# Line passes: one filler matmul of 448 columns a step in place of two of 512 and 128

## The chip, the cores and the metric

The kernel runs as one program on the 8 cores of one Trainium2 chip, each core with four of the 32 images. The metric is the device time in microseconds of the slowest core. An engine is called here by its short name: PE is TensorE (PEld its weight loads), DVE is VectorE, ACT is ScalarE, POOL is GpSimd, SP is SyncE.

## What is computed

The input is a float32 tensor of 32 images, 32 channels and 56 by 56 pixels. Four residual layers follow one another; ahead of each the activations are normalised per image and channel.

```python
x = x + _L0_conv_ref(_gn(x), ...)   # rank-4 mixture of 3x3 convolutions
x = x + _L1_conv_ref(_gn(x), ...)   # two state-space scans over the pixels
x = x + _L2_conv_ref(_gn(x), ...)   # 5x5 depthwise convolution
x = x + _L3_conv_ref(_gn(x), ...)   # spatial passes
```

The change lies in the last layer. It runs over the rows of the image downward, then upward, and then over the columns to the right and to the left; each line takes in the line before it:

```python
def step(carry, s):
    new = s + jax.nn.relu(conv1d(carry, w, b))   # 9 taps, 32 -> 32 channels
    return (new, new)
_, out = lax.scan(step, slices[0], slices[1:])
```

## The kernel before, in words

The first three layers fill the time up to about 940 us. The last layer is `part_spatial`. Its tile `ROWS_T` (and, for the columns, `COLS_T`) holds the whole activation of a core: 128 partitions are 4 quarters of a line times 32 channels, and each line has 56 values per partition (`STEP`, 14 blocks times 4 images). A pass is a chain of lines that can't be reordered. There are four passes, listed in `PASSES`, of 55, 54, 55 and 54 lines, 218 in all (below, line n is the n-th of them, from 1). The passes 1 and 2 write `ROWS_T`, 3 and 4 write `COLS_T`.

For line n the engines do this:

- PE (L1833) multiplies the line before by the 9-tap weights, in three bands (the same block of columns, the neighbour to the left, the neighbour to the right), each as two halves of 64 output rows: 6 float32 matmuls of 56 or 52 columns, of which the trace shows 12 records. They accumulate on top of what is already in the bank `CV[n % 2]`. The first of them waits for line n-1 (`s_line`).
- PE (L1794, `put_slice`) then starts the sum of line n+1 in the other bank: an identity matmul of `BIASED`, the line's own value plus bias, again in two halves (4 records). It waits for ACT's `s_pre`.
- PE (L1782, `keep_warm`) then issues the filler matmuls of the step: they multiply a tile of zeros, `warm`, in bf16 with the full 128 by 128 array and write to a bank `IDLE` that nobody reads. No semaphore hangs on them. `WARM_WIDTHS` lists their columns.
- DVE (L1983) takes the maximum of the bank and the line, writes the line, and raises `s_line`.

The order on PE is the order of the code, written out by hand: for each line the convolution, the slice for the next line, the fillers. The convolution of the next line stands behind the fillers.

```python
if n > 1:
    pe.wait_ge(s_line, n - 1)
...
if k < steps:
    put_slice(p, k + 1)
elif p < 3:
    put_slice(p + 1, 1)
for width in WARM_WIDTHS:
    keep_warm(1, width)
```

Other fillers, which `WARM_X3`, `WARM_ROWS` and a `keep_warm(12)` between the row and column passes set, are all of 512 columns.

ACT has its own work beside the passes. It adds the bias to the lines of a pass (L1882), and it turns finished lines: rows into columns after pass 2 (L1897, `turn_piece`), columns into the output's layout after pass 4 (L1909, `out_piece`). Both are cut into four groups (`TURN_GROUPS`), the third of which, (2, 6), can begin when 47 lines of the pass are done; seven or eight lines are then still to come. The last group, (0, 2), waits for the end of the pass, and DVE takes half of it. POOL adds the residual to each group of the output (L1775), DVE to the last one (L1996), and one store ends the kernel.

Of the kernel before, what the change touches and what calls it, by code (L numbers as in the profile page):

```python
# [1639 lines left out]

TURN_GROUPS = ((10, 14), (6, 10), (2, 6), (0, 2))

WARM_WIDTHS = (512, 128)
WARM_X3 = 24
WARM_ROWS = 12

# [3 lines left out]
def part_spatial(nc, I, X2, R, bank, fixed, projection, depthwise, out):  # L1650
# [6 lines left out]
    with ExitStack() as ctx:  # L1657
# [91 lines left out]
        with nc.Block() as block:  # L1749
# [28 lines left out]
            def _(pe):  # L1778
                def keep_warm(n, width=512):

                    for _ in range(n):
                        nc.tensor.matmul(IDLE[:, 0:width], warm[:, 0:P], warm[:, 0:width], start=True, stop=True)  # L1782

                def put_slice(p, k):

                    if p == 2 and k == 1:
                        keep_warm(12)
                        pe.wait_ge(s_turn, len(PIECES) * (len(TURN_GROUPS) - 1) + HALF_PIECES)
                        pe.wait_ge(s_turn2, HALF_PIECES)
                    at = (PASSES[p][1] + k * PASSES[p][2]) * STEP  # L1790
                    n = BASE[p] + k
                    pe.wait_ge(s_pre, n)
                    for m0 in range(0, P, HALF_M):
                        nc.tensor.matmul(CV[n % 2][m0:m0 + HALF_M, 0:STEP], eye[:, m0:m0 + HALF_M],  # L1794
                                         BIASED[:, p % 2, at:at + STEP], start=True, stop=False)
# [27 lines left out]
                for p, (buf, first, way, steps) in enumerate(PASSES):  # L1823
                    for k in range(1, steps + 1):
# [15 lines left out]
# [4 lines that stand above are left out]
# [288 lines left out]
```

## Time and profile before

| what | value |
|---|---|
| median of 3 runs | 1206.76 us (1206.04 to 1207.78) |
| the profiled execution | 1207.18 us |
| its span on the slowest core (core 6) | 1205.3 us |
| spans of the eight cores | 1195.0 to 1205.3 us |
| PE busy | 859.6 us (71%) |
| DVE busy | 849.2 us (70%) |
| ACT busy | 775.5 us (64%) |
| POOL busy | 718.3 us (60%) |
| line 1 to line 218 on DVE | 974.3 to 1191.9 us |

The busy shares are averages over stages that have nothing in common; the stage of the line passes is the last fifth of the span. Ends of matmuls are modelled in the trace, starts are recorded, so starts are what to compare.

### The profile page before, as it was taken

The numbers are of one execution on the slowest core, as the hardware profiler recorded it, in microseconds if no ns is written. First come the engines' busy times: TensorE is split into PE (matmuls) and PEld (weight loads), VectorE is DVE, ScalarE is ACT, GpSimd is POOL, SyncE is SP. The second block draws the span as 40 slices with busy tenths as digits, with TensorE's granted clock in tenths as the row PEclk, the third lists the DMA queues.
The fourth block names the chain that finished last, engine by engine and source line by source line (L and its number), as shares of the span: only waits on it lengthen the run. The fifth ranks groups of instructions, "written<-read, shape, count | busy, mean of one in ns | idle before, by whom it ended". The sixth has DMA issues, their size and how long they took to land. (4 is left out here: it accounts for less than half of the span.)

```text
span 1205.3 us, 19677 instructions; the slowest of 8 cores (1195.0 to 1205.3 us)
## 1 busy us (share of the span) xinstructions
PE 859.6 (71%) x6951; PEld 358.9 (30%) x6951; DVE 849.2 (70%) x941; ACT 775.5 (64%) x1710; POOL 718.3 (60%) x466
## 2 busy tenths in 40 slices
PE   0998656655666666666665666676667789999995
PEld 0443211211122112212211221122122356666663
DVE  4252159899999999999999999999998732222222
ACT  1256668777777877786787767777854186653265
POOL 5100159899998988898889888988997200000001
PEclk9989758787788888888887787788878989999998
DMA  7700186786777777667768666777772000000001
GB/s 168 145 1 1 48 192 149 161 185 157 161 163 164 162 165 156 151 157 165 157 138 190 149 147 150 167 155 157 154 163 62 23 2 2 2 2 3 2 2 55
DMA packets 45302, 136.63 MB, mean 113 GB/s; under 512 B 12728, under 2 KB 18738, under 8 KB 44946
## 3 DMA queue, kind: packets, MB, share of 16 engines
q1 hardware_dynamic: 45202, 135.36, 50.3%
q8 instruction: 55, 0.90, 0.3%
q14 instruction: 45, 0.37, 0.1%
HBM read 107.81 MB, written 16.11 MB: 103 GB/s over the span
## 5 line engine op out<-in xcount | busy, mean ns | idle before, releaser
L703 POOL TENSOR_TENSOR a_arena<-a_arena 128x896 f32<-128x896 f32 x223 | 435.4, 1965 | 69.4 <-PE k_bank L861 33.0
L1157 DVE TENSOR_TENSOR_SCAN a_arena<-k_pair,a_arena 128x898 f32<-128x898 f32 x224 | 447.2, 2012 | 8.4 <-ACT k_pair L1038 7.9
L1038 ACT ACTIVATE k_pair<-a_arena,a_a_neg 128x448 f32<-128x448 f32 x448 | 264.8, 623 | 89.7 <-DVE a_arena L1157 82.9
L847 PE MATMUL k_bank<-a_B,a_sel 96*128 96x448 bf16 x224 | 94.6, 422 | 227.4 <-DVE a_arena L1143 170.4
L1143 DVE TENSOR_TENSOR a_arena<-k_bank,a_arena 128x896 f32<-128x896 f32 x140 | 150.8, 1077 | 46.5 <-PE k_bank L847 26.3
L1220 POOL TENSOR_TENSOR a_arena<-a_BS,a_arena 128x896 f32<-128x896 f32 x84 | 150.4, 1791 | 15.2 <-issue 7.0
L1775 POOL TENSOR_TENSOR d_OUT<-d_OUT,d_X3BC 128x896 f32<-128x896 f32 x3 | 6.3, 2086 | 237.9 <-ACT d_OUT L1909 237.9
L861 PE MATMUL k_bank<-a_arena,k_ksel 128*32 128x448 f32 x896 | 130.4, 663 | 2.4 <-DVE a_arena L703 1.6
L847 PEld LDWEIGHTS k_bank<-a_B,a_sel 96*128 96x128 bf16 x224 | 23.5, 105 | 316.6 <-DVE a_arena L1143 203.3
L1782 PE MATMUL k_bank<-d_warm 128*128 128x512 bf16 x484 | 109.4, 315 | 0.0
L247 PE MATMUL k_bank<-a_arena 96*128 96x448 f32 x168 | 70.9, 579 | 29.1 <-DMA a_arena<-a_arena 29.1
L1455 PE MATMUL k_bank<-k_X,k_w_d 64*64 64x208 f32 (+7 forms) x414 | 84.4, 380 | 0.0
L1983 DVE TENSOR_TENSOR d_ROWS_T<-k_pair,d_ROWS_T 128x56 f32<-128x56 f32 x109 | 23.6, 216 | 86.2 <-PE k_pair L1833 86.2
L1983 DVE TENSOR_TENSOR d_COLS_T<-k_pair,d_COLS_T 128x56 f32<-128x56 f32 x109 | 23.6, 216 | 85.6 <-PE k_pair L1833 85.6
L312 ACT ACTIVATE k_X<-a_XH 32x112 f32<-32x112 f32 x112 | 45.3, 404 | 58.2 <-DVE a_XH L357 55.6
L1012 ACT ACTIVATE a_BS<-k_bank 128x448 f32<-128x448 f32 x84 | 45.3, 539 | 48.7 <-PE k_bank L847 48.7
L1794 PE MATMUL k_pair<-d_BIASED,d_eye 128*64 128x56 f32 x872 | 63.4, 224 | 1.6 <-ACT d_BIASED L1882 1.6
L1833 PE MATMUL k_pair<-d_COLS_T,d_wr 128*64 128x52 f32 (+1 forms) x1308 | 60.9, 228 | 0.0
L1833 PE MATMUL k_pair<-d_ROWS_T,d_wr 128*64 128x52 f32 (+1 forms) x1308 | 60.9, 228 | 0.0
L797 PE MATMUL k_bank<-a_arena,a_w_dtp 128*128 128x448 f32 x56 | 51.8, 1028 | 6.4 <-DVE a_arena L1109 6.4
L352 DVE TENSOR_TENSOR a_arena<-k_bank,a_arena 128x448 f32<-128x448 f32 x28 | 17.4, 624 | 54.7 <-PE k_bank L247 54.6
L1833 PEld LDWEIGHTS k_pair<-d_COLS_T,d_wr 128*64 128x64 f32 x1308 | 46.9, 137 | 28.8 <-DVE d_COLS_T L1983 28.5
(195 smaller groups left out, 1457.3 us busy)
## 6 DMA issues: line engine op xcount, KB each, us to landing
a_arena<-dd_scratch SPq DMA_DIRECT2D x112, 448.0 KB, 7.9
a_arena<-c_scratch SPq DMA_DIRECT2D x224, 224.0 KB, 5.7
dd_scratch<-a_arena SPq DMA_DIRECT2D x28, 448.0 KB, 2.6
a_arena<-a_XH SPq DMA_DIRECT2D x112, 56.0 KB, 7.7
a_arena<-a_arena SPq DMA_DIRECT2D x12, 232.0 KB, 11.6
a_arena<-a_arena SPq DMA_DIRECT2D x12, 174.0 KB, 15.0
a_arena<-cw_scratch SPq DMA_DIRECT2D x4, 392.0 KB, 6.4
c_scratch<-a_CR SPq DMA_DIRECT2D x28, 56.0 KB, 7.4
```

The source lines that it names most:

```text
L247: ins = nc.tensor.matmul(CV[u % 3][:, 0:CHW], wconv[:, kw, :], stv[:, i, c * ROWS:(c + 1) * ROWS, kw:kw + W], start=(kw == 0), stop=(kw == 2))
L703: eng.tensor_tensor(HC[:, gu % 4, :, :], HS[:, gu % UNITS_M, :, 1:], CS[:, g % C_SLOTS, gu % HALF_UNITS, :].unsqueeze(1).to_broadcast([P, ...
L847: nc.tensor.matmul(BK[:, 0:T], sel[:, u, :], B3[:, k % 2, :], start=True, stop=True).then_inc(s_bsp, 1)
L861: ins = nc.tensor.matmul(Y[C * q:C * (q + 1), 0:T], ssum[:, :], HC[:, gu % 4, q % DG, :], start=False, stop=(pair % NG == NG - 1))
L1038: ins = nc.scalar.activation(decays(gu, dg), DDB[:, k % 2, br * DG + dg, 0, :], ACT.Exp, scale=a_neg[:, a:a + 1])
L1143: nc.vector.tensor_tensor(DB[:, gu % DB_SLOTS, :, 1:], BK[:, 0:T].unsqueeze(1).to_broadcast([P, DG, T]), DDB[:, k % 2, br * DG:(br + 1) * ...
L1157: nc.vector.tensor_tensor_scan(h, pairs[gu % 2][:, DA_AT:DA_AT + DG * T1], b, 0.0, ALU.mult, ALU.add).then_inc(s_scan, 1)
L1220: nc.gpsimd.tensor_tensor(DB[:, gu % DB_SLOTS, :, 1:], row.unsqueeze(1).to_broadcast([P, DG, T]), DDB[:, k % 2, br * DG:(br + 1) * DG, 1, ...
L1455: ins = nc.tensor.matmul(to[:, :, w0 * B:w1 * B], w_d[src, t, dst], rhs[:, :, (w0 + band) * B:(w1 + band) * B], start=(n == 0), stop=(n == ...
L1782: nc.tensor.matmul(IDLE[:, 0:width], warm[:, 0:P], warm[:, 0:width], start=True, stop=True)
L1794: nc.tensor.matmul(CV[n % 2][m0:m0 + HALF_M, 0:STEP], eye[:, m0:m0 + HALF_M], BIASED[:, p % 2, at:at + STEP], start=True, stop=False)
L1833: ins = nc.tensor.matmul(CV[n % 2][m0:m0 + HALF_M, lo * B:hi * B], w, buf[:, at + (lo + band) * B:at + (hi + band) * B], start=False, stop ...
```

## The change

The table of filler widths has one entry in place of two. It is read only in the loop over the lines.

```diff
-WARM_WIDTHS = (512, 128)
+WARM_WIDTHS = (448,)
 WARM_X3 = 24
 WARM_ROWS = 12
```

On PE, in the middle of pass 1, the order before is this (a row is one group of equal matmuls; k_pair holds the banks of the sums, k_bank the bank `IDLE`, d_wr the weights):

```order
844 L1833 MATMUL k_pair<-d_ROWS_T,d_wr 64x56 x2
845 L1833 MATMUL k_pair<-d_ROWS_T,d_wr 64x52 x4
846 L1794 MATMUL k_pair<-d_BIASED,d_eye 64x56 x2
847 L1782 MATMUL k_bank<-d_warm 128x512
848 L1782 MATMUL k_bank<-d_warm 128x128
849 L1833 MATMUL k_pair<-d_ROWS_T,d_wr 64x56 x2
```

One step there is six convolution matmuls, two for the next slice and two fillers. With the change the same place reads:

```order
844 L1833 MATMUL k_pair<-d_ROWS_T,d_wr 64x56 x2
845 L1833 MATMUL k_pair<-d_ROWS_T,d_wr 64x52 x4
846 L1794 MATMUL k_pair<-d_BIASED,d_eye 64x56 x2
847 L1782 MATMUL k_bank<-d_warm 128x448
848 L1833 MATMUL k_pair<-d_ROWS_T,d_wr 64x56 x2
```

Only the two filler rows became one; PE has 1697 such rows in place of 1915, 218 fewer, one for each line. The orders of DVE, ACT, POOL and SP are the same as before.

## Rows read from the trace of the kernel before

**Rows 1.** The page: span, and the 40 slices of PE and of its clock.

```profile
span 1205.3 us, 19677 instructions; the slowest of 8 cores (1195.0 to 1205.3 us)
...
PE   0998656655666666666665666676667789999995
...
PEclk9989758787788888888887787788878989999998
```

**Rows 2.** Chain that ended last, 976 to 1080 us, by line.

```profile
by line: PE k_pair L1833 49.5%; PE k_bank L1782 38.4%; PE k_pair L1794 12.2%
```

**Rows 3.** Line L1983, the DVE part of a line: first and last start, idle time.

```profile
L1983 DVE TENSOR_TENSOR d_ROWS_T<-k_pair,d_ROWS_T x109: 215/216/218, 974.3 to 1080.8; 128x56 f32<-128x56 f32 x109
L1983 DVE TENSOR_TENSOR d_COLS_T<-k_pair,d_COLS_T x109: 215/216/218, 1085.4 to 1191.9; 128x56 f32<-128x56 f32 x109
...
  PE k_pair L1833: 171.8, 218
```

**Rows 4.** Timeline of one step: start us, length us, engine, line, operation [idle before].

```profile
1012.12 0.43 PEld L1833 LDWEIGHTS k_pair<-d_ROWS_T,d_wr 128*64 128x64 f32 x12 [0.26 <-DVE d_ROWS_T L1983]
1012.12 0.56 PE L1833 MATMUL k_pair<-d_ROWS_T,d_wr 128*64 128x56 f32 x12
1012.46 0.20 PEld L1794 LDWEIGHTS k_pair<-d_BIASED,d_eye 128*64 128x64 f32 x4
...
1012.73 0.11 PEld L1782 LDWEIGHTS k_bank<-d_warm 128*128 128x128 bf16 x2
1012.73 0.45 PE L1782 MATMUL k_bank<-d_warm 128*128 128x512 bf16 x2
1012.75 0.21 DVE L1983 TENSOR_TENSOR d_ROWS_T<-k_pair,d_ROWS_T 128x56 f32<-128x56 f32 x1 [0.77 <-PE k_pair L1833]
```

**Rows 5.** The end of that step: the second filler alone, then the next convolution.

```profile
1012.96 0.22 PE L1782 MATMUL k_bank<-d_warm 128*128 128x128 bf16 x1
1013.11 0.20 PEld L1833 LDWEIGHTS k_pair<-d_ROWS_T,d_wr 128*64 128x64 f32 x4 [0.26 <-DVE d_ROWS_T L1983]
```

**Rows 6.** Line 1: fillers, DVE (late here, idle 2.99 us) and the convolution of line 2.

```profile
974.25 0.45 PE L1782 MATMUL k_bank<-d_warm 128*128 128x512 bf16 x2
974.31 0.22 DVE L1983 TENSOR_TENSOR d_ROWS_T<-k_pair,d_ROWS_T 128x56 f32<-128x56 f32 x1 [2.99 <-PE k_pair L1833]
...
974.48 0.22 PE L1782 MATMUL k_bank<-d_warm 128*128 128x128 bf16 x1
974.63 0.20 PEld L1833 LDWEIGHTS k_pair<-d_ROWS_T,d_wr 128*64 128x64 f32 x4 [0.26 <-DVE d_ROWS_T L1983]
```

**Rows 7.** Timeline elsewhere: an idle PE that waits for DVE, two places.

```profile
834.48 1.07 DVE L1143 TENSOR_TENSOR a_arena<-k_bank,a_arena 128x896 f32<-128x896 f32 x1
...
835.61 0.10 PEld L847 LDWEIGHTS k_bank<-a_B,a_sel 96*128 96x128 bf16 x1 [5.36 <-DVE a_arena L1143]
...
941.84 0.95 DVE L1917 BATCH_NORM_AGGREGATE d_mv<-k_bst 128x2 f32<-128x42 f32 x4 [1.34 <-PEq L1579]
...
942.84 0.16 PEld L1804 LDWEIGHTS k_pair<-d_mv,k_ksel 128*32 128x32 f32 x8 [1.78 <-DVE d_mv L1917]
```

**Rows 8.** Timeline between the row and column passes, PE: fillers in a row, then line 110.

```profile
1080.69 2.76 PE L1782 MATMUL k_bank<-d_warm 128*128 128x512 bf16 x12
1084.11 0.33 PE L1794 MATMUL k_pair<-d_BIASED,d_eye 128*64 128x56 f32 x4 [0.65 <-ACT d_BIASED L1882]
1084.37 0.45 PE L1782 MATMUL k_bank<-d_warm 128*128 128x512 bf16 x2
1084.74 0.33 PE L1833 MATMUL k_pair<-d_COLS_T,d_wr 128*64 128x56 f32 x4
```

**Rows 9.** Timeline of ACT at the end of pass 2 and at the end of pass 4.

```profile
1074.18 6.56 ACT L1897 ACTIVATE d_COLS_T<-d_ROWS_T 32x224 f32<-32x224 f32 x16 [9.23 <-DVE d_ROWS_T L1983]
1081.08 2.51 ACT L1897 ACTIVATE d_COLS_T<-d_ROWS_T 32x112 f32<-32x112 f32 x8 [0.34 <-DVE d_ROWS_T L1983]
...
1185.28 13.43 ACT L1909 ACTIVATE d_OUT<-d_COLS_T 32x224 f32<-32x224 f32 x24 [5.67 <-DVE d_COLS_T L1983]
```

**Rows 10.** Windows: length, busy time (and instructions) of PE, PEld, DVE, ACT, POOL; granted PE clock; DMA.

```profile
790.00:800.00 10.00, 8.25 (x47) 2.75 (x41) 8.89 (x6) 7.45 (x17) 7.93 (x5) 1.00 0.69 148
800.00:807.00 7.00, 1.21 (x3) 0.31 (x3) 7.00 (x7) 5.05 (x11) 6.67 (x5) 0.55 0.59 126
...
822.00:830.00 8.00, 5.52 (x28) 2.00 (x24) 6.89 (x5) 5.81 (x14) 6.63 (x5) 1.00 0.75 172
...
976.00:1078.00 102.00, 102.00 (x1865) 68.36 (x1862) 22.40 (x104) 66.04 (x155) 0.00 (x0) 1.00 0.01 3
```

**Rows 11.** Timeline in the scans, PE: the same group of matmuls at either clock.

```profile
797.55 0.96 PE L861 MATMUL k_bank<-a_arena,k_ksel 128*32 128x448 f32 x8
...
807.20 1.72 PE L861 MATMUL k_bank<-a_arena,k_ksel 128*32 128x448 f32 x8
```

## The prediction

> **What bounds the kernel now.** I read the page first: the last fifth of the span has PE at 9 tenths and its clock at 9 or more [rows 1]. Then the chain that ended last, over the middle of the row passes: it holds nothing but PE, and 38.4% of it is L1782, the fillers [rows 2]. That alone proves little, because ends of matmuls are modelled and a filler seems busy beyond its work. So I looked for which of two routes from one line to the next really ends last. Both begin behind the convolution of a line. Route A goes through DVE: it takes the maximum, raises the semaphore, and PE may load the next weights. Route B is PE's own order: the fillers must have gone through before the next convolution can start.
>
> The length of a step comes from line L1983: 108 intervals from 974.3 to 1080.8 us, and again from 1085.4 to 1191.9, which is 0.986 us each time [rows 3]. The timeline of one step shows where it goes. The convolution starts at 1012.12, the first filler at 1012.73, DVE at 1012.75 for 0.21 or 0.22, so it is done at about 1012.97 [rows 4]; the second filler starts at 1012.96 and the next convolution's weight load at 1013.11 [rows 5]. The load thus comes 0.14 behind DVE's end and 0.15 behind the start of the second filler.
>
> Which of the two holds it? Two sets of rows say the filler does. The first is line 1, where DVE starts late: 974.31, done at 974.53. The next load is at 974.63, only 0.10 after DVE's end, and again 0.15 after the second filler (974.48) [rows 6]. So DVE's signal needs 0.10 us at most. The second set is places where PE is idle and waits for DVE alone: 834.48 + 1.07 = 835.55 against a load at 835.61, and 941.84 + 0.95 = 942.79 against 942.84 [rows 7]. There the signal takes 0.05 to 0.06. In a normal step the load comes 0.14 after DVE, so about 0.08 us of every step is waiting for fillers. Route B ends last.
>
> **The change, part by part.** It removes 218 fillers of 128 columns and shortens 218 from 512 to 448. Nothing else moves.
>
> Route B now: the second filler starts 0.23 after the first (1012.73 to 1012.96), the load another 0.15 later [rows 4, 5], 0.38 together; line 110 confirms 0.37 (1084.37 to 1084.74) [rows 8]. Twelve fillers of 512 in a row take 2.76, of which the last one's modelled end is about 0.38, so (2.76 - 0.38) / 11 = 0.216 per filler, 0.42 ns a column [rows 8]. Against that the first filler of a step costs about 0.01 more (0.23 in place of 0.216, and I take 0.226), and the second's 0.15 is 0.054 of columns plus 0.094 until a load for another shape of matmul gets in. A single filler of 448 should then take 0.01 + 0.189 + 0.094 = 0.293. Saved: 0.375 - 0.293 = 0.082 us.
>
> Route A after it: DVE starts 0.02 behind the filler, lasts 0.216 and signals in 0.055, which is 0.291. The two routes come out level, within the 0.01 to which I read the rows. The gain of a step is therefore 0.08 by either route, and I take **0.082 us**. The bounds: at worst the signal needs the full 0.10 of line 1 [rows 6] and the gain is 0.04; at best it needs 0.05 and the 448 filler costs nothing beside, and the gain is 0.09. I take the value near the upper end because 0.05 to 0.06 stands at two unrelated places, and 0.10 only where the filler held PE as well.
>
> The weight load of the removed filler is worth nothing by itself: both filler loads run within 0.11 us, side by side with the first filler [rows 4].
>
> Here the Trainium skill speaks against the change. First the row: the load of the next convolution comes 0.15 after the start of a 128-column filler [rows 5]. TensorE: Matmul & The Clock Gate, section Back-to-back issue gap, puts the spacing behind a matmul of N columns at N / 2.4 + 2.5 ns, which for 512 and 128 would be 0.27 us, so the fillers would be over before DVE's signal at 0.29, and this change would be worth nothing. The row disagrees by 0.09 us, and the constant 0.15 of line 1 and the normal step does too; I go by the rows.
>
> **How many steps count.** The end is set by ACT, not by line 218: its last 24 output pieces run without a gap from 1185.28, for 13.43 us [rows 9], and began on line 211 (1185.4 + 101 x 0.986 = 1185.0 is its DVE part). Lines 212 to 218 gain nothing. At the end of pass 2 ACT is nearly late too: its third group starts at 1074.18 upon line 102 and takes 6.56 us, the last group starts at 1081.08, after 0.34 us of idle time [rows 9]. Seven faster steps would bring line 109 by 0.57 us; only 0.34 of that can be used, and then ACT is what is late.
>
> The sum: line 1 to 2, where DVE is late, gives 0.04; lines 2 to 102 are 100 steps, 8.20; lines 102 to 109 give 0.34; the fillers ahead of line 110's convolution stand on the path as well (1084.37 to 1084.74 with no DVE between [rows 8]) and give 0.08; lines 110 to 211 are 101 steps, 8.28. Together **16.9 us**. ACT's other groups and the bias adds have cover: ACT idles 9.23 us before that third group and 5.67 before the output's [rows 9], against 16 x 0.082 = 1.3 us that it loses.
>
> The profiled execution took 1207.18 us, 0.4 above the median of 1206.76. Its own time would become 1190.3, the median 1189.9.
>
> **The rivals.**
>
> *The clock falls (slower).* The fillers keep PE active, and they lose 192 of 640 columns. In the scans the clock does fall: from 800 to 807 us PE is busy 1.21 us of 7 and the granted clock is 0.55, its level of 1.2 GHz for most of it [rows 10]. TensorE: Matmul & The Clock Gate, section Part 1: The HAM clock gate, says that the share of pulses let through follows how busy PE was recently, so fewer filler columns push the wrong way. The price: the same group of 8 matmuls takes 0.96 us at full and 1.72 us at half clock, a factor of 1.79 [rows 11]. A step of 0.904 is nearly all PE's, so it would take 1.62, 0.71 more. It decides once 0.082 / 0.71, or 12 in 100 steps, run at the low level. At 27 in 100 steps (a granted clock of about 0.8, as in the middle slices [rows 1]) it costs 209 x 0.27 x 0.71 = 40 us: about 1230. Against it: the clock was 1.00 over 790 to 800 and 822 to 830 us with PE busy 8.25 of 10 and 5.52 of 8 us, while in the passes it is busy throughout [rows 10]. After the change the longest stretch without a stream is a small part of one step of 0.9 us; where the clock fell PE had been idle for microseconds.
>
> *The fillers were hidden anyway (no change).* Then DVE's signal really takes 0.14 in this place, say because a wait in a full queue is answered later than in an empty one. Time 1206.8. Against it stands line 1 with 0.10.
>
> *The signal takes 0.10 (a smaller gain).* Then 202 steps give 0.04 each, some 8 us: about 1198.5. Only the lack of an unhindered case in this stage speaks for it.
>
> *PE is still late.* If the 448 filler costs more than its columns tell (a fixed price for any filler, say 0.03 more), the gain is 0.05 a step: 1196 or so.
>
> **How the numbers follow.** The forecast, 1188.5 to 1192, has 0.79. The smaller gains have 0.11 together, no change 0.04, the lower clock 0.06. The lower end of the range is the best signal (0.09 a step, 18.4 us, and the spread of the runs): 1187.5. The upper end takes in the dearer filler: 1196. What a measurement can tell from no change here is about 0.2%, 2.4 us. Faster by more than that: 0.79 + 0.11 = 0.90. Within it: 0.04. Slower: 0.06.
>
> **What would show it.** Right: L1983 starts some 0.904 us apart, from 974.3 to about 1072 and over as long a stretch for the columns; the convolution's load comes 0.05 to 0.06 behind DVE's end and 0.29 behind the filler's start; the clock stays 1.00 in the passes; ACT's idle time before its last group at the end of pass 2 is gone, and the turn starts 0.2 us late; its last 24 pieces still take 13.4 us. Wrong: a step that stays near 0.986 (hidden fillers), one of 0.94 (slow signal or dear filler: which of them, the distances to DVE and to the filler tell), or a granted clock under 1.00 anywhere between 976 us and the end of the passes.

## The result and the profile after

| | before | one filler of 448 |
|---|---|---|
| median | 1206.49 us | 1190.43 us |
| runs | 1206.04 to 1207.78 (4) | 1188.04 to 1192.71 (4) |
| profiled execution | 1207.18 us | 1191.45 us |
| its span, slowest core | 1205.3 us | 1189.7 us |
| first DVE line to the end of the span | 231.0 us | 214.0 us |

The ratio of the times is 0.9858, with a 95% interval of 0.983 to 0.9885: faster by 1.2 to 1.7%. The forecast was 1189.9. In whole times the gain is 1206.49 - 1190.43 = 16.1 us. But whole times of the changed kernel spread over 4.7 us; so below the stage itself is the measure, from the start of the first DVE line (first start in the row of L1983) to the end of the span: 1205.3 - 974.3 = 231.0 before, 1189.7 - 975.7 = 214.0 after. It repeats better: on the eight cores of each of two profiled executions of the changed kernel it took 213.6 to 214.0 us, while its start lay anywhere from 965.0 to 975.7. Executions in which the cores of one die lost clock and time are left out of all ratios and medians below.

Line L1983 after, the answer to [rows 3]:

```profile
L1983 DVE TENSOR_TENSOR d_ROWS_T<-k_pair,d_ROWS_T x109: 215/217/218, 975.7 to 1073.3; 128x56 f32<-128x56 f32 x109
L1983 DVE TENSOR_TENSOR d_COLS_T<-k_pair,d_COLS_T x109: 216/217/218, 1078.1 to 1175.7; 128x56 f32<-128x56 f32 x109
...
  PE k_pair L1833: 154.0, 218
```

108 intervals in 97.6 us are 0.904 a line, against 0.986. DVE's own part is the same, 0.216 to 0.217; what shrank is its idle time, 154.0 us in place of 171.8. One step of the timeline, on PE, PEld and DVE, answers to [rows 4, 5]:

```profile
1010.30 0.43 PEld L1833 LDWEIGHTS k_pair<-d_ROWS_T,d_wr 128*64 128x64 f32 x12 [0.20 <-DVE d_ROWS_T L1983]
...
1010.91 0.36 PE L1782 MATMUL k_bank<-d_warm 128*128 128x448 bf16 x1
...
1010.93 0.22 DVE L1983 TENSOR_TENSOR d_ROWS_T<-k_pair,d_ROWS_T 128x56 f32<-128x56 f32 x1 [0.69 <-PE k_pair L1833]
...
1011.20 0.43 PEld L1833 LDWEIGHTS k_pair<-d_ROWS_T,d_wr 128*64 128x64 f32 x12 [0.20 <-DVE d_ROWS_T L1983]
```

The load comes at 1011.20, which is 0.29 behind the filler's start and 0.05 behind DVE's end (1010.93 + 0.22 = 1011.15). Before it was 0.14 behind DVE. From the convolution to the filler nothing moved (0.61). The clock, and ACT at the two places of [rows 9]:

```profile
977.00:1070.00 93.00, 93.00 (x1753) 66.07 (x1751) 22.31 (x103) 65.53 (x154) 0.00 (x0) 1.00 0.01 3
1081.00:1168.00 87.00, 87.00 (x1637) 61.86 (x1638) 20.82 (x96) 40.43 (x122) 4.17 (x2) 1.00 0.01 3
```

```profile
1067.25 9.10 ACT L1897 ACTIVATE d_COLS_T<-d_ROWS_T 32x224 f32<-32x224 f32 x24 [7.90 <-DVE d_ROWS_T L1983]
...
1169.64 13.42 ACT L1909 ACTIVATE d_OUT<-d_COLS_T 32x224 f32<-32x224 f32 x24 [4.33 <-DVE d_COLS_T L1983]
```

The granted clock is 1.00 in both stretches. ACT's 16 and 8 turning pieces, once with 0.34 us of idle time between them, are now one row of 24: ACT is what is late at the turn. Its last 24 output pieces still take 13.4 us.

### The profile page after: what moved, and what is told of

Same layout as the page of the kernel before. It is cut to its first block and busy times, and to the rows that moved or that the text cites. A ratio compares the mean times of both kernels' runs of the same rounds, so it can differ in the third digit from the quotient of the medians.

```text
span 1189.7 us, 19234 instructions; the slowest of 8 cores (1180.8 to 1189.7 us)
## 1 busy us (share of the span) xinstructions
PE 838.3 (70%) x6726; PEld 354.5 (30%) x6733; DVE 853.6 (72%) x941; ACT 775.6 (65%) x1710; POOL 719.0 (60%) x466
## 5 line engine op out<-in xcount | busy, mean ns | idle before, releaser
L1782 PE MATMUL k_bank<-d_warm 128*128 128x448 bf16 (+1 forms) x263 | 91.4, 375 | 0.3 <-issue 0.2
L1983 DVE TENSOR_TENSOR d_ROWS_T<-k_pair,d_ROWS_T 128x56 f32<-128x56 f32 x109 | 23.6, 217 | 77.2 <-PE k_pair L1833 77.2
L1983 DVE TENSOR_TENSOR d_COLS_T<-k_pair,d_COLS_T 128x56 f32<-128x56 f32 x109 | 23.6, 217 | 76.8 <-PE k_pair L1833 76.8
L852 PE MATMUL k_bank<-a_arena,a_diag_d 128*128 128x448 f32 x56 | 29.1, 602 | 37.4 <-ACT k_XM L1002 37.4
```

## The experiments

Widths are a one-line edit of the changed kernel. Five of the kernels ran once: (320, 128), (512, 512), the one of 64 output rows, and the two with none ahead of the passes. The table gives for each the time of a line (first and last start in the row of L1983, row passes, divided by 108), the stage, and the granted clock in the passes; cores are the slowest of each profile.

| kernel | a line, us | stage, us | clock in the passes |
|---|---|---|---|
| before: (512, 128) | 0.986 | 231.0 | 1.00 |
| changed: (448,) | 0.904 | 214.0 | 1.00 |
| changed, run again later | 0.904 | 213.7 | 1.00 |
| (384,) | 0.903 | 213.4 | 1.00 |
| (512,) | 0.930 | 219.1 | 1.00 |
| (320, 128) | 0.906 | 214.5 | 1.00 |
| (512, 512) | 1.146 | 264.4 | 1.00 |
| none | 0.903 | 212.9 | 1.00 |
| none, none ahead of the passes | 1.233 rows, 0.903 columns | 249.5 | 0.50 rows |
| (448,), none ahead of the passes | 0.918 (three slow steps) | 215.1 | 0.50 up to 979.0, 1.00 from 979.5 us on |
| (512, 128), 64 output rows | 0.903 | 213.1 | 1.00 |

### Is DVE's route the floor now? 384 columns

```diff
-WARM_WIDTHS = (448,)
+WARM_WIDTHS = (384,)
```

> One filler of 384 columns a line. Theory (with 448 the two routes are level, and DVE's is the floor): a line still takes 0.903 us; the next convolution's load stays 0.054 us behind DVE's end and 0.291 behind the filler's start, so the time is that of the 448 kernel, within 0.5 us. Rival (the filler is still what ends last, DVE's signal could come sooner): 64 columns fewer at 0.42 ns save 0.027 us a line, a line takes 0.876 us and the kernel some 5.5 us less. Clock 1.00 in the passes under both.

```profile
1012.19 0.34 PE L1782 MATMUL k_bank<-d_warm 128*128 128x384 bf16 x1
...
1012.48 0.43 PEld L1833 LDWEIGHTS k_pair<-d_ROWS_T,d_wr 128*64 128x64 f32 x12 [0.20 <-DVE d_ROWS_T L1983]
```

These are the filler and the next load in the timeline of that kernel. The filler has 64 columns less and the load still comes 0.29 behind it; a line stays at 0.903. Its median was 1192.49 us in 4 runs (ratio to the kernel before 0.9862, interval 0.982 to 0.9904). The theory holds: with 448 the fillers and DVE's route end together, to 0.001 us a line.

### Are columns paid in full on the other side? 512, and twice 512

> One filler of 512 columns a line. Theory (route B costs 0.01 + 0.42 ns a column + 0.094 us): the load comes 0.318 us behind the filler's start, 0.026 later than with 448, and a line takes 0.930 us: some 5.4 us over the 448 kernel, about 1195.5. Rival (the number of fillers is what cost the time, not their columns): the load stays at 0.29 and a line at 0.903, no difference to 448 columns.

A line took (1071.5 - 971.1) / 108 = 0.930 us; in its timeline the filler starts at 1012.87 and the load at 1013.19, 0.32 apart:

```profile
1012.87 0.39 PE L1782 MATMUL k_bank<-d_warm 128*128 128x512 bf16 x1
...
1013.19 0.43 PEld L1833 LDWEIGHTS k_pair<-d_ROWS_T,d_wr 128*64 128x64 f32 x12 [0.23 <-DVE d_ROWS_T L1983]
```

The median was 1195.84 us (ratio 0.9898, 0.987 to 0.9926), as computed, and the stage 5.1 us longer than with 448. So 448 is just at the bend: below it at most 0.001 us a line is won, above it each column costs.

> Two fillers of 512 columns a line. Theory (route B is 0.01 + 0.42 ns a column + 0.094 us and once it ends last each column is paid in full): 384 columns more than the kernel before add 0.160 us, a line takes 1.147 us, some 33 us over the kernel before. Rival (the fillers' ends overlap with what follows once DVE is through): less than 0.1 us a line more.

It took 1241.74 us in one run, 34.5 over the median of the kernel before on the same chip (1207.22), and a line (1099.3 - 975.5) / 108 = 1.146 us. The 384 further columns cost 0.160 a line: 0.42 ns each, with nothing hidden.

### Columns, or the number of fillers? 320 and 128

> Two fillers a line of 320 and 128 columns, 448 in all. Theory (columns count, the number of fillers does not): the load comes 0.29 us behind the first filler's start, 0.15 behind the second's, and a line takes 0.903 to 0.907 us. Rival (a second filler has a price of its own, 0.03 us or more): a line takes 0.93 us or more, 6 us over the 448 kernel.

A line took (1071.6 - 973.7) / 108 = 0.906 us, the time of the one run was 1190.09 us. The fillers end last here, 0.003 above the floor, and that is all that a second filler costs beside its columns; with 0.03 more the line would have been 0.93. It was the 192 columns that the change took away that paid, not the one instruction.

### What are the 0.09 us behind the last column? Fillers of 64 output rows

The kernel before, with both its fillers, in the shape of the convolution's matmuls:

```diff
 for width in WARM_WIDTHS:
-    keep_warm(1, width)
+    nc.tensor.matmul(IDLE[0:HALF_M, 0:width], warm[:, 0:HALF_M], warm[:, 0:width], start=True, stop=True)
```

> The kernel before with its two fillers of 512 and 128 columns, but each filler uses 64 output rows, the shape of the convolution's own matmuls, in place of 128. Theory (the 0.094 us behind the last filler column, and the 0.15 us ahead of the first filler, are the price of changing the shape of the array): both shrink to about 0.06, the fillers are over 0.05 to 0.1 us earlier, DVE's route ends last again and a line takes 0.903 to 0.91 us in spite of 640 filler columns. Rival (the 0.094 is there behind any filler, whatever its shape): a line stays at 0.987 and the load 0.147 behind the second filler's start.

```profile
1012.46 0.29 PE L1794 MATMUL k_pair<-d_BIASED,d_eye 128*64 128x56 f32 x4
1012.58 0.43 PE L1843 MATMUL k_bank<-d_warm 128*64 128x512 bf16 x2
...
1012.97 0.43 PEld L1833 LDWEIGHTS k_pair<-d_ROWS_T,d_wr 128*64 128x64 f32 x12 [0.28 <-DVE d_ROWS_T L1983]
```

With 640 columns of filler a line takes 0.903 us, as if there were none. The first filler starts 0.12 behind the start of the slice's matmuls, where it was 0.22 with 128 rows (1010.69 to 1010.91 in the changed kernel), and the load comes again with DVE. That shows the price ahead of the fillers, but not the one behind them: 0.10 us saved in front is enough to hide the fillers behind DVE. The place that shows it is line 110, where no DVE stands between the fillers and the convolution:

```profile
1075.03 0.38 PE L1843 MATMUL k_bank<-d_warm 128*64 128x512 bf16 x1
1075.07 0.29 PE L1833 MATMUL k_pair<-d_COLS_T,d_wr 128*64 128x56 f32 x2
1075.25 0.22 PE L1843 MATMUL k_bank<-d_warm 128*64 128x128 bf16 x1
1075.30 0.45 PE L1833 MATMUL k_pair<-d_COLS_T,d_wr 128*64 128x56 f32 x9
```

Two things differ from the kernel before, where the convolution came 0.15 behind the second filler. After the second filler it goes on 0.055 later (1075.247 to 1075.302 in the single records), so the 0.094 behind the last column is gone. And its first two records start at 1075.07, 0.04 behind the first filler and ahead of the second: matmuls of 64 output rows run side by side with fillers of 64 that were issued before them, where in the kernel before none came through a filler of 128. All eight cores show both. So about 0.1 us on either side of the fillers was the change between a matmul of 64 output rows and one of 128, and a line of the kernel before paid for it twice; how much the running side by side adds in the other lines, where DVE ends last, can't be seen. The same 0.08 a line as in the change is had without taking away a column.

### Do the fillers hold the clock? None in the loop

```diff
-WARM_WIDTHS = (448,)
+WARM_WIDTHS = ()
```

> No filler in the line loop at all. Theory (DVE's route is the floor, the fillers only keep the clock): at full clock a line would still take 0.903 us and nothing would be won; the clock decides. If the clock falls in the passes, as it did in the scans where PE was idle, a line at the lower level takes up to 0.3 us more (the 0.34 us from the first to the last convolution record doubled), and were all of them low the kernel would take some 60 us more than with 448 columns; I expect a granted clock between 0.5 and 0.9 in the passes and 10 to 60 us more. Rival (the fillers do nothing for the clock here): granted clock 1.00 and the time of the 448 kernel.

```profile
985.00:1065.00 80.00, 60.10 (x1421) 48.40 (x1416) 19.30 (x89) 54.56 (x111) 0.00 (x0) 1.00 0.01 2
1090.00:1160.00 70.00, 52.68 (x1246) 42.56 (x1247) 16.71 (x78) 28.00 (x80) 2.09 (x1) 1.00 0.01 3
```

My expectation failed here. The windows of this kernel show PE busy for 60.10 of 80 us and the clock at 1.00 throughout; the median was 1190.10 us (ratio 0.9837, 0.9799 to 0.9875). In this run the lines held the full clock by themselves, on all eight cores (0.902 to 0.904 us a line). The stage is 1.1 us shorter than with 448; half of it is the turn, where the load of line 110 no longer stands behind a filler (from the last row line to the first column line 4.3 us, 1072.9 to 1077.2, against 4.8).

### What do they do, then? None in the loop and none ahead; 448 and none ahead

```diff
-WARM_WIDTHS = (448,)
-WARM_X3 = 24
-WARM_ROWS = 12
+WARM_WIDTHS = ()
+WARM_X3 = 0
+WARM_ROWS = 0
```

> No filler in the line loop and none ahead of the passes (the 24 and the 12 of 512 columns gone; the 12 between row and column passes stay). Theory (the lines by themselves hold a full clock but do not bring it back; the fillers ahead do): the passes start at the lower level and stay there until the fillers before the columns or longer, granted clock 0.5 over the row passes, a line takes 1.2 to 1.3 us there, the stage some 30 us longer than with 448. Rival (the lines raise the clock by themselves): clock 1.00 within some 10 us of the start of the passes, and less than 5 us longer.

```profile
L1983 DVE TENSOR_TENSOR d_ROWS_T<-k_pair,d_ROWS_T x109: 216/216/218, 991.9 to 1125.1; 128x56 f32<-128x56 f32 x109
...
970.00:980.00 10.00, 1.46 (x8) 0.70 (x8) 10.00 (x16) 0.41 (x1) 0.50 (x1) 0.75 0.00 0
980.00:1000.00 20.00, 8.96 (x140) 7.63 (x142) 8.16 (x27) 13.80 (x46) 0.00 (x0) 0.50 0.01 2
1000.00:1040.00 40.00, 36.04 (x526) 30.48 (x522) 6.91 (x32) 30.32 (x30) 0.00 (x0) 0.50 0.01 2
...
1100.00:1140.00 40.00, 35.06 (x536) 27.10 (x533) 8.58 (x40) 24.04 (x85) 0.00 (x0) 0.64 0.01 2
1140.00:1200.00 60.00, 45.02 (x1064) 36.21 (x1059) 14.53 (x67) 20.58 (x70) 0.00 (x0) 1.00 0.01 2
```

Here the clock stayed at 0.50, its level of 1.2 GHz, through all row passes, with PE busy for 36.04 of 40 us, and rose only with the 12 fillers ahead of the columns; from then on the same lines ran at 1.00 with PE busy for 45.02 of 60. A row line took 1.233 us on every core. Against the run with none in the loop but with those ahead, the stage is 249.5 - 212.9 = 36.6 us longer: that is the price of the low clock, nearly all of it in the row passes. The one run took 1243.2 us, more than that alone would make of it; its slowest core began the passes only at 991.9 us, the other seven at 963.5 to 976.4, and why is not shown. The Trainium skill, TensorE: Matmul & The Clock Gate, section Part 1: The HAM clock gate, says that the clock follows how busy PE was recently. These rows bear it out only in part: the same lines ran at either level, according to what ran before them.

The other half of the pair keeps the 448 columns a line and drops only the 24 and 12 fillers ahead.

> 448 columns a line, but none of the 24 and 12 fillers ahead of the passes. Theory (what the fillers in the loop are for is to bring the clock back after an idle stretch): clock back at 1.00 within the first 20 us of the passes, the stage 0 to 8 us longer than with the fillers ahead. Rival (448 columns a line are too few to bring it back): granted clock 0.5 over the row passes and 30 us or more longer.

Five lines of its timeline, on DVE:

```profile
975.68 0.22 DVE L1983 TENSOR_TENSOR d_ROWS_T<-k_pair,d_ROWS_T 128x56 f32<-128x56 f32 x1 [3.35 <-PE k_pair L1833]
977.16 0.22 DVE L1983 TENSOR_TENSOR d_ROWS_T<-k_pair,d_ROWS_T 128x56 f32<-128x56 f32 x1 [1.27 <-PE k_pair L1833]
978.69 0.22 DVE L1983 TENSOR_TENSOR d_ROWS_T<-k_pair,d_ROWS_T 128x56 f32<-128x56 f32 x1 [1.31 <-PE k_pair L1833]
979.88 0.22 DVE L1983 TENSOR_TENSOR d_ROWS_T<-k_pair,d_ROWS_T 128x56 f32<-128x56 f32 x1 [0.98 <-PE k_pair L1833]
980.79 0.22 DVE L1983 TENSOR_TENSOR d_ROWS_T<-k_pair,d_ROWS_T 128x56 f32<-128x56 f32 x1 [0.69 <-PE k_pair L1833]
```

The first lines take 1.48, 1.53 and 1.19 us, and from 979.88 on a line takes 0.91 and then 0.90. The stage costs 1.1 us more than with the fillers ahead, the run took 1192.58 us. So that is what a filler in the loop is for here: it isn't needed to hold the clock, it brings it back within some lines. Without the fillers ahead it is worth the pair's difference, 249.5 - 215.1 = 34.4 us.

The same kernel with the 448 columns on 64 output rows:

> As the run with 448 columns and no fillers ahead of the passes, but the 448-column filler of a line uses 64 output rows in place of 128. Theory (for the clock such a filler does what the full one does): clock back at 1.00 within the first 20 us of the passes, the stage from line 1 to the end about 215 us. Rival (half the array is too little): granted clock 0.5 over the row passes, 30 us longer, as with no filler at all.

```profile
974.00:980.00 6.00, 1.07 (x20) 1.10 (x21) 2.06 (x3) 5.51 (x11) 0.00 (x0) 0.50 0.01 3
980.00:990.00 10.00, 9.70 (x175) 6.86 (x173) 2.17 (x10) 10.00 (x44) 0.00 (x0) 0.82 0.01 2
990.00:1060.00 70.00, 66.74 (x1320) 44.28 (x1316) 16.91 (x78) 49.48 (x97) 0.00 (x0) 1.00 0.01 3
```

The lines begin at 980.1; the clock is 0.82 in the next ten us and 1.00 behind them. The stage was 1194.3 - 980.1 = 214.2 us. A filler of half the output rows brought the clock back as well. While the clock was still low its first lines took 1.23 us, where those with a filler of 128 rows took 1.48 and 1.53.

### Who sets the end? DVE takes 5 of ACT's pieces

```diff
                 v.wait_ge(s_line, BASE[4])
+                for i, b in PIECES[:SHARED]:
+                    to, src = out_piece(i, b, TURN_GROUPS[-2])
+                    nc.vector.tensor_copy(to, src).then_inc(s_o2, 1)
```

`SHARED` is 5. ACT skips those five, and POOL and DVE wait for both engines' counts.

> The 448 kernel; DVE, after the last line, copies 5 of the 16 output pieces of the third group that ACT copies there. Theory (the end is set by ACT's 24 pieces from line 211 on, so lines 212 to 218 gain nothing): ACT needs 19 pieces, about 10.3 us, DVE some 11 us from line 211, and the stretch from line 211 to the end shrinks by about 2.2 us, from 20.0 to 17.8. Rival (something else ends last there, line 218 or POOL's sum): no shorter stretch, or under 0.5 us.

```profile
1177.74 1.87 DVE L1997 COPY d_OUT<-d_COLS_T 32x224 f32<-32x224 f32 x5
1179.65 4.01 DVE L2000 COPY d_OUT<-d_COLS_T 32x112 f32<-32x112 f32 x8
...
1179.77 2.08 POOL L1779 TENSOR_TENSOR d_OUT<-d_OUT,d_X3BC 128x896 f32<-128x896 f32 x1 [10.50 <-ACT d_OUT L1914]
1179.93 2.03 DVE L2000 COPY d_OUT<-d_COLS_T 32x112 f32<-32x112 f32 x1
```

The stage went to 1189.9 - 977.5 = 212.4 us, 1.3 to 1.6 less than with 448, where 2.2 were expected. The median was 1191.72 us (ratio 0.985, 0.9827 to 0.9873). The theory that ACT sets the end holds, with a smaller size: DVE became the later of the two, because its 8 copies of 32 by 112 took 4.01 us, where they take 2.25 in the changed kernel. The last row shows where the time went. Seven of the eight copies took 0.25 us each, as all eight do in the changed kernel; the one that started at 1179.93, just behind the start of POOL's sum, took 2.03 and ended 0.11 behind the end of that sum (1181.96 against 1181.85). It is the same on all eight cores, and on all eight of the next run: the first copy that starts within POOL's sum ends with it. In the changed kernel the copies are over before POOL's sum starts. No run leaves POOL's sum out, so the cause is read from the times alone. An estimate from these rows: without the wait DVE would have been through at about 1181.9, level with ACT (1171.42 + 10.35 = 1181.77), and the end 1.8 us sooner.

### Both together

> The 448 kernel with both findings: the filler of 448 columns uses 64 output rows (the shape of the convolution), and DVE copies 5 of ACT's 24 last output pieces. Expected: a line stays at DVE's route, 0.903 us; the turn between row and column passes is some 0.2 us shorter (4.5 us); the stretch from line 211 to the end is 18.8 us in place of 20.0. The stage from line 1 to the end takes about 212.1 us against 213.6 to 214.0 with 448: 1.5 us less, at the edge of what the whole time can show. Rival: the two don't add up, the stage stays above 213.

```profile
L1988 DVE TENSOR_TENSOR d_ROWS_T<-k_pair,d_ROWS_T x109: 216/217/219, 983.9 to 1081.3; 128x56 f32<-128x56 f32 x109
L1988 DVE TENSOR_TENSOR d_COLS_T<-k_pair,d_COLS_T x109: 216/217/218, 1085.8 to 1183.3; 128x56 f32<-128x56 f32 x109
```

The changed kernel ran once more beside it, as its measure:

> The 448 kernel once more, on the same chip as the others of this call, as their measure. Expected: 1190 to 1192 us, a line 0.903 us, the stage from line 1 to the end 213.6 to 214.0 us.

The two gains add: a stage of 1195.7 - 983.9 = 211.8 us against 213.7, so 1.9 us less. The turn between rows and columns has 0.3 of it (4.5 us in place of 4.8), the end the rest. In whole times that can't be told: 1189.45 us (ratio to the kernel before 0.9864, 0.9824 to 0.9905) against 1190.04 (0.9881, 0.9826 to 0.9937), with intervals that overlap nearly wholly.

## Why the prediction was right, and where it was not

**Which route ends last: right.** The step was read as filler-bound from the 0.10 of line 1 and the 0.05 to 0.06 elsewhere. The load now comes 0.05 behind DVE, and 384 columns change a line by 0.001.

**The size of a step: right.** 0.082 us were forecast and 0.986 - 0.904 = 0.082 measured. The terms were tested apart: 0.42 ns a column (512, and twice 512) and, from the 0.32 behind a filler of 512 less 64 columns, the 0.29 of a filler of 448. The 0.29 in the changed kernel itself is no test, because DVE's route gives the same. The 0.01 for the first filler of a step was taken, not tested.

**The fillers hidden by the spacing rule: rightly rejected, and now with a reason.** The load behind the last filler comes 0.15 us later between matmuls of unlike shape and 0.055 later when the filler has the shape of its neighbours. That the 0.094 was a price for another shape was a guess in half a sentence then; the run of 64 rows shows it at line 110. By the Trainium skill, TensorE: Matmul & The Clock Gate, section Back-to-back issue gap, N / 2.4 + 2.5 ns would be 0.056 us behind 128 columns. The traces agree where the shape stays the same (0.055), and not where it changes (0.15).

**Where the gain stops: right in place.** ACT's idle time before the last turning group is gone, and the interval between the passes grew from 4.6 to 4.8 us, about as 0.23 of lateness less 0.08 would have it. (The prediction writes 1185.4 for the start of line 110; its row has 1085.4, and the 1185.0 worked out from it is right.) The last 24 pieces take 13.4 us as before, and the run with 19 of them ended sooner. The stage lost 17.0 us where the sum had 16.9; that the two agree to 0.1 is partly luck, as the stage itself varies by up to 0.4 between cores.

**A cover I called whole is not.** The bias adds were to have cover everywhere. At the hand-over from pass 1 to pass 2, and again from 3 to 4, one line now takes 0.02 longer: DVE's idle time there is 0.71 in place of 0.69, while ACT starts the bias adds of the new pass. Neither the kernel before nor the one without fillers has such a longer line, so it is the slack that went. Worth about 0.05 us in all.

**The rival of the clock: rightly kept small, but for a wrong reason.** I argued from how little of a step would be idle, and when I later took all fillers out I still expected the clock to fall. It did not. The danger lies elsewhere: in passes that begin at the low level. A line at the lower level, put at 1.62 us, measured 1.48 and 1.53 with 448 columns.

**The prices of the smaller-gain rivals** (a signal of 0.10, a dear filler) did not come to pass.

## What to carry to other kernels

Before a filler is shortened, find the route that ends last by distances between starts, not by shares of a chain: one step in which the other engine happens to be late, and one place where the signal is alone, give the slack to 0.01 us. Give a filler the shape of the matmuls beside it; that was worth as much here as the whole change (a stage of 213.1 against 214.0 us), and it brought the clock back as well. Behind the bend a shorter filler buys nothing, so keep the longest one that is hidden, and ask what brings the clock back, not only what holds it. Before DVE is given work in place of ACT, look whether POOL is busy then: one copy that began within POOL's sum took 1.8 us longer here, out of a gain of 3.1 us on ACT (13.42 to 10.35).

## What the runs showed of the hardware beyond what was expected

- Going from float32 matmuls of 64 output rows to a bf16 one of 128 and back costs about 0.1 us each way: 0.22 against 0.12 from the slice to the filler, and 0.149 against 0.055 from the start of a 128-column filler to the convolution.
- With fillers of 64 output rows, matmuls of 64 output rows issued after a 512-column filler started 0.04 us behind its start, 0.18 ahead of the next filler: the two run side by side.
- The granted clock of these lines depends on what went before: 1.00 with PE busy for 60.10 of 80 us, and 0.50 with PE busy for 36.04 of 40.
- At 0.50 a line without fillers took 1.233 us against 0.903; the clock costs 0.33 there, not a doubling.
- Of DVE's eight copies of 32 by 112, the one that started within POOL's sum took 2.03 us and ended 0.11 behind that sum; the others took 0.25, on all eight cores of two runs.
